# Windowed attention in score tiles of 64 queries of two heads, with block-diagonal Q

## The edit

A score tile now has 64 queries of each of two heads as its 128 weight columns, stored block-diagonally (QX; zeros in the rows of the other head), and streams an 80-key window of a K that is no longer padded (KT). A step has four such matmuls in two banks, each put between projection matmuls. Two tiles of 64 keys are transposed together (two transposes of 128 columns), the last 16 keys of each window are picked by a matmul with a 32-column selection, and VectorE spreads them over four blocks with a factor that is one or zero (`quarter`). The evacuation of K is now one VectorE copy, that of Q is shared by VectorE and ScalarE, one head each. The end rows of V are 60 copies of 16 x 512 instead of 56 of 16 x 256.

```diff
-KWIN = 144
+SUB = 64
+SUBS = OWN // SUB
+KWIN = SUB + 2 * HALO
+ENDQ = SUB - 2 * HALO
...
-QUERIES = 2 * KWIN
+PAIR = 2 * KWIN
...
+    tends = banks[5][:, 128:160]
...
+    def pt_part(g, par):
+
+        rows = slice(64 * par, 64 * par + 64)
+        return (pt(g)[rows, :].rearrange("p (i r c) -> p i r c", r=2, c=128)[:, :, par, :],
+                tbank[rows, 0:256].rearrange("p (i c) -> p i c", c=128))
+
+    def pt_end(g):
+
+        return ptail[:, (g % 2) * 128:(g % 2 + 1) * 128]
...
+    def q_copy(gg, h2):
+        ph, gi = divmod(gg, 5)
+        c0, wd = groups[gi][1:]
+        k0 = (c0 - HALO) // SUB
+        return (qx(ph)[h2 * 64:h2 * 64 + 64, k0:k0 + wd // SUB, h2, :],
+                qkbanks[gg % 3][h2 * 64:h2 * 64 + 64, 0:wd].rearrange("p (k c) -> p k c", c=SUB))
...
-                    g_.tensor_mul(pu(r_), ts3(r_)[:, :, 0:128],
-                                  rtotal(r_)[:, :, None].broadcast_to([128, 4, 128])).then_inc(normed, 1)
+                    g_.tensor_mul(pu(r_).rearrange("p (u c) -> p u c", c=SUB), ts3(r_)[:, :, 0:SUB],
+                                  rtotal(r_)[:, :, None].broadcast_to([128, 4, SUB])).then_inc(normed, 1)
...
-                t.matmul(sbanks[i][:, 0:QUERIES], qt(ph)[:, 128 * b:128 * b + 128],
-                         ktz(ph)[:, :, 128 * b:128 * b + KWIN], start=True, stop=True).then_inc(score_mm, 1)
...
+                last = t.matmul(sbanks[i][:, u * KWIN:(u + 1) * KWIN], qx(ph)[:, k, :, :].rearrange("p h c -> p (h c)"),
+                                kt(ph)[:, SUB * k:SUB * k + KWIN], start=True, stop=True)
+                if u == 1:
+                    last.then_inc(score_mm, 1)
...
-                for u in range(4):
-                    t.transpose(tbank[:, u * 128:u * 128 + 128], pu(g)[:, u, :], ident[:])
-                last = t.transpose(tbank[:, 512:640], p_ends(g), rolled[:])
-                last.then_inc(p_tr, 1)
+                    t.wait_ge(ends_ev, g)
+                for i in range(2):
+                    t.transpose(tbank[:, i * 128:i * 128 + 128], pu(g)[:, i * 128:i * 128 + 128], ident[:])
+                t.matmul(tends, p_ends(g), endsel[:], start=True, stop=True).then_inc(p_tr, 1)
...
                 t.wait_ge(p_ev, g + 1)
+                t.wait_ge(ends_ev, g + 1)
...
-                last = t.matmul(obank[:].rearrange("p (u c) -> p u c", c=128)[:, :, 112:128], Vt4[:, ph, g % 4, :],
-                                ptail[:, (g % 2) * 64:(g % 2) * 64 + 64], start=False, stop=True)
+                last = t.matmul(obank[:].rearrange("p (u c) -> p u c", c=SUB)[:, :, ENDQ:SUB], Vt4[:, ph, g % 4, :],
+                                pt_end(g), start=False, stop=True)
...
-                between(0)
+                between(0, 4)
                 if step(g):
-                    scores(g, 0)
-                between(1)
-                between(2)
+                    scores(g, 0, 0)
+                between(4, 5)
                 if step(g):
-                    scores(g, 1)
-                between(3)
+                    scores(g, 0, 1)
+                between(5, 14)
+                if step(g):
+                    scores(g, 1, 0)
+                between(14, 15)
+                if step(g):
+                    scores(g, 1, 1)
+                between(15, 20)
                 if step(h):
                     values(h)
...
-                    s.copy(pt(h), tbank[:, 0:512])
-                    for i in range(2):
-                        last = s.copy(pt_end(h, i), tbank[64 * i:64 * i + 64, 512:528][:, None, :].broadcast_to([64, 2, 16]))
+                    for par in range(2):
+                        dst, src = pt_part(h, par)
+                        last = s.copy(dst, src)
                     last.then_inc(p_ev, 1)
...
-                    v.tensor_copy(ktz(ph)[0:64, 0, c0:c0 + wd], qkbanks[gg % 3][0:64, 0:wd]).then_inc(k_evv, 1)
+                    v.tensor_copy(kt(ph)[:, c0:c0 + wd], qkbanks[gg % 3][:, 0:wd]).then_inc(k_ev, 1)
                 else:
-                    v.tensor_copy(qt(ph)[:, c0 - 8:c0 - 8 + wd], qkbanks[gg % 3][:, 0:wd]).then_inc(q_ev, 1)
+                    dst, src = q_copy(gg, 0)
+                    v.tensor_copy(dst, src).then_inc(q_evv, 1)
...
+                if step(e):
+                    v.wait_ge(p_ev, e + 1)
+                    if e >= 2:
+                        v.wait_ge(o_mm, e - 1)
+                    v.tensor_mul(pt_end(e).rearrange("p (u c) -> p u c", c=32), tends[:, None, :].broadcast_to([128, 4, 32]),
+                                 quarter[:, :, None].broadcast_to([128, 4, 32])).then_inc(ends_ev, 1)
```

More of the change, by code:

```diff
@@ L22 @@
 TOK = OWN + 2 * HALO
-KWIN = 144
+SUB = 64
+SUBS = OWN // SUB
+KWIN = SUB + 2 * HALO
+ENDQ = SUB - 2 * HALO
 KG = 347
-SW = NT * KWIN
-PSTEP = 5 * 128
+SW = SUBS * KWIN
+PSTEP = 3 * 128
 NEG = -1.0e30
@@ L96, in build_program @@
     ident = place("identb", 128, BF16, at_small)
-    rolled = place("rolledb", 128, BF16, at_small + 256)
+    endsel = place("endselb", 32, BF16, at_small + 256)
     tst = place("tst", NT * 16, F32, at_small + 512)
@@ L124, in build_program @@
     Vt = place("Vt", 16 * 4 * 128, BF16, at_f + 24576)
[L125 to L133, removed]
+    KT = place("KT", 2 * TOK, BF16, at_f + 40960)
+    QX = place("QX", 2 * 2 * OWN, BF16, at_f + 45120)
+    tstrip = place("tstrip", 12 * KWIN, F32, at_f + 53312)
+    pstrip = place("pstrip", 2 * PSTEP, BF16, at_f + 57152)
+    ptbuf = place("ptbuf", 8 * 128, BF16, at_f + 58688)
+    ptail = place("ptail", 2 * 128, BF16, at_f + 60736)
+    maskm = place("maskm", SW, BF16, at_f + 61248)
+    maskb = place("maskb", SW, BF16, at_f + 63808)
+    quarter = place("quarter", 4, F32, at_f + 66368)
+    vhal = place("vhal", NB, F32, at_f + 66944, rows=64)
     lnw = place("lnw", D, BF16, at_f + 8192)
@@ L209, in v_evac, with v_end @@
         return (VTOK4[:, 4 * ng:4 * ng + 4, vt, :], vbanks[n % 4][:].rearrange("p (h c) -> p h c", c=128))
-    def v_end(ng, b, h2):
-        p0 = 32 * (2 * (b % 2) + h2)
-        return Vt4[p0:p0 + 16, 4 * ng:4 * ng + 4, b // 2, 64 * h2:64 * h2 + 64]
+    def v_end(ng, k):
+        p0 = 32 * (k % 4)
+        return Vt4[p0:p0 + 16, 4 * ng:4 * ng + 4, k // 4, :]
     def v_by_dve(n):
@@ L231, in build_program @@
     group_mm = sem("qk_group_mm")
-    q_ev = sem("q_evacuated")
-    k_evv = sem("k_evacuated_v")
-    k_evs = sem("k_evacuated_s")
+    q_evv = sem("q_evacuated_v")
+    q_evs = sem("q_evacuated_s")
+    k_ev = sem("k_evacuated")
     mask_in = [sem("maskm_in"), sem("maskb_in")]
@@ L244, in build_program @@
     p_ev = sem("p_evacuated")
+    ends_ev = sem("p_ends_evacuated")
     o_mm = sem("o_mm")
@@ L256, in wslot, with qx, kt @@
         return wbf[:, (n % 4) * D:(n % 4 + 1) * D]
[L258 to L262, removed]
+    def qx(ph):
+        return QX[:, (ph % 2) * 2 * OWN:(ph % 2 + 1) * 2 * OWN].rearrange("p (k h c) -> p k h c", h=2, c=SUB)
+    def kt(ph):
+        return KT[:, (ph % 2) * TOK:(ph % 2 + 1) * TOK]
     def ts(g):
@@ L270, in pu @@
     def pu(g):
-        return pstrip[:, (g % 2) * PSTEP:(g % 2) * PSTEP + 512].rearrange("p (u c) -> p u c", c=128)
+        return pstrip[:, (g % 2) * PSTEP:(g % 2) * PSTEP + 256]
     def p_ends(g):
-        return pstrip[:, (g % 2) * PSTEP + 512:(g % 2 + 1) * PSTEP]
+        return pstrip[:, (g % 2) * PSTEP + 256:(g % 2 + 1) * PSTEP]
     def pt(g):
         return ptbuf[:, (g % 2) * 512:(g % 2 + 1) * 512]
-    def pt_end(g, i):
-        return ptail[64 * i:64 * i + 64, (g % 2) * 64 + 32 * i:(g % 2) * 64 + 32 * i + 32].rearrange(
-            "p (h c) -> p h c", c=16)
-    def window(mask_, g, i):
-        b = 2 * (g % 4) + i
-        return mask_[:, b * KWIN:(b + 1) * KWIN][:, None, :].broadcast_to([128, 2, KWIN])
+    def pt_part(g, par):
[4 more added lines that the diff above has]
+        return ptail[:, (g % 2) * 128:(g % 2 + 1) * 128]
+    def window(mask_, g, i):
+        k0 = 4 * (g % 4) + 2 * i
+        return mask_[:, k0 * KWIN:(k0 + 2) * KWIN].rearrange("p (u c) -> p u c", c=KWIN)
+    def q_copy(gg, h2):
[4 more added lines that the diff above has]
+                qkbanks[gg % 3][h2 * 64:h2 * 64 + 64, 0:wd].rearrange("p (k c) -> p k c", c=SUB))
     def neg_max(g):
@@ L304, in o_out @@
         return (attnT[h2 * 64:h2 * 64 + 64, ph * OWN + 256 * i:ph * OWN + 256 * i + 256]
-                .rearrange("p (b c) -> p b c", c=128),
-                obank[h2 * 64:h2 * 64 + 64, :].rearrange("p (b h c) -> p b h c", h=2, c=128)[:, :, h2, :])
+                .rearrange("p (b c) -> p b c", c=SUB),
+                obank[h2 * 64:h2 * 64 + 64, :].rearrange("p (b h c) -> p b h c", h=2, c=SUB)[:, :, h2, :])
     def fw_strip(i):
@@ L509, in _ @@
                 ng, vt = V_ITEMS[n]
-                if 1 <= vt < 8:
+                if vt < 8:
                     g_.wait_ge(*v_evacuated(n))
-                    for h2 in range(2):
```

(95 more changed lines are left out.)

## The computation

```python
qkv = (x @ qkv_w.T).reshape(Bb, Nn, 3, H, hd).transpose(2, 0, 3, 1, 4)   # H = 32, hd = 64
q, k, v = (qkv[0], qkv[1], qkv[2])
attn = jnp.einsum('bhnd,bhmd->bhnm', q, k) * scale
m = _local_mask(WINDOW, Nn)            # j >= i - 8 and j < i + 8
attn = jnp.where(m != 0.0, attn * m, -jnp.inf)
attn = jax.nn.softmax(attn, axis=-1)
out = jnp.einsum('bhnm,bhmd->bhnd', attn, v)
...
x = x + _layernorm(_L0_attn_ref(_layernorm(x), ...))     # with the output projection
x = x + _layernorm(_L0_ffn_ref(_layernorm(x), ...))      # sign(weight) matmul, scaled
```

## Where the time went without the edit

| | before |
|---|---|
| time, median of 3 runs | 663.6 us (663.52 to 663.73) |
| profiled execution, span of the slowest core | 661.5 us (cores 658.1 to 661.5) |
| TensorE busy | 621.4 us, 94% |
| VectorE, ScalarE, GpSimd busy | 412.8, 340.2, 244.2 us |
| share of the chain that ended last: TensorE, DMA | 81%, 10% |

### One profiled run, no edit

The page is one execution under the profiler, slowest core; times in us unless marked ns, Lnnn a source line. Parts: engine busy times, 40 slices in busy tenths (PEclk is TensorE's granted clock), DMA queues, the critical chain, the costliest instruction groups (busy, mean ns, idle before and its releaser), DMA issues.

```text
span 661.5 us, 12799 instructions; the slowest of 8 cores (658.1 to 661.5 us)
## 1 busy us (share of the span) xinstructions
PE 621.4 (94%) x3664; PEld 330.6 (50%) x3664; DVE 412.8 (62%) x798; ACT 340.2 (51%) x1016; POOL 244.2 (37%) x394
## 2 busy tenths in 40 slices
PE   0799999999999999999999999899999999999990
PEld 0544444445666666666666666444444444444440
DVE  5975100203667777777777777532888884776766
ACT  3352000101778888888888888812544341424344
POOL 6112132122766777766676776700010010000000
PEclk9999999999999999999999999999999999999996
DMA  7999959920346666565566663795768869547465
GB/s 218 266 242 228 159 90 154 169 49 1 65 96 122 118 121 125 127 128 129 128 128 123 123 125 82 128 162 167 212 191 240 202 191 355 126 127 221 161 174 207
DMA packets 35028, 102.24 MB, mean 155 GB/s; under 512 B 18946, under 2 KB 18946, under 8 KB 28674
## 3 DMA queue, kind: packets, MB, share of 16 engines
q0 software_dynamic: 10944, 67.11, 45.2%
q1 hardware_dynamic: 24018, 34.31, 20.8%
HBM read 114.00 MB, written 16.78 MB: 198 GB/s over the span
## 4 chain that ended last, share of the span: by engine, by line
PE 81%; DMA 10%; DVE 3%; issue 2%; ACT 2%; POOL 0%; DVEq 0%; ACTq 0%; POOLq 0%
PE bank L631 33%; PE bank L700 26%; PE bank L592 14%; DMA xbuf<-x_shard 5%; DMA Wp<-proj_wt 5%; PE bank L647 2%; PE bank L655 2%; PE bank L668 2%; ACT junk L919 1%; DVE bnst L963 1%; ACT fbuf L925 1%; PE bank L608 1%; DVE fbuf L1103 1%; PE bank L656 0%; DVE fbuf L1204 0%
## 5 line engine op out<-in xcount | busy, mean ns | idle before, releaser
L631 PE MATMUL bank<-lnT,wbf 128*128 128x512 bf16 (+2 forms) x1280 | 248.4, 338 | 0.0
L631 PEld LDWEIGHTS bank<-lnT,wbf 128*128 128x128 bf16 x1280 | 122.8, 98 | 83.6
L893 ACT ACTIVATE tstrip<-tstrip,soft 128x144 f32<-128x144 f32 x256 | 103.0, 403 | 37.4 <-DVE soft L1083 36.5
L478 POOL TENSOR_TENSOR tstrip<-tstrip,maskb 128x288 f32<-128x288 f32 x128 | 93.3, 730 | 75.0 <-DVE tstrip L1006 74.8
L700 PE MATMUL bank<-Wp,attnT 128*128 128x512 bf16 x512 | 112.9, 379 | 1.5 <-DMA Wp<-proj_wt 1.0
L592 PE MATMUL bank<-vwbf,lnT 128*128 128x512 bf16 x512 | 112.9, 381 | 0.0
L700 PE MATMUL bank<-Wf,attnT 128*128 128x512 fp8e4 x512 | 110.7, 379 | 0.0
L1006 DVE TENSOR_TENSOR tstrip<-bank,maskm 128x288 f32<-128x288 f32 x128 | 58.1, 454 | 49.5 <-PE bank L647 48.0
L700 PEld LDWEIGHTS bank<-Wf,attnT 128*128 128x128 bf16 x512 | 50.1, 98 | 60.4
L700 PEld LDWEIGHTS bank<-Wp,attnT 128*128 128x128 bf16 x512 | 49.6, 98 | 60.5 <-issue 2.4
L592 PEld LDWEIGHTS bank<-vwbf,lnT 128*128 128x128 bf16 x512 | 49.9, 98 | 59.4 <-issue 1.4
(11 more groups left out here) (109 smaller groups left out, 683.8 us busy)
## 6 DMA issues: line engine op xcount, KB each, us to landing
fwstage<-ffn_wt SPq DMA_DIRECT2D x32, 512.0 KB, 6.5
wbf<-qk_strips POOLq DMA_DIRECT2D x32, 512.0 KB, 6.7
xbuf<-x_shard POOLq DMA_DIRECT2D x8, 1024.0 KB, 17.6
Wp<-proj_wt POOLq DMA_DIRECT2D x4, 2048.0 KB, 33.7
xre<-x_shard POOLq DMA_DIRECT2D x8, 1024.0 KB, 8.1
y_scratch<-abuf POOLq DMA_DIRECT2D x8, 1024.0 KB, 5.0
ybuf<-y_scratch SPq DMA_DIRECT2D x8, 1024.0 KB, 8.3
out<-fbuf POOLq DMA_DIRECT2D x7, 1024.0 KB, 10.1
```

Source lines behind the costliest of these rows:

```text
L478: g_.tensor_add(ts3(g)[:, 2 * i:2 * i + 2, :], ts3(g)[:, 2 * i:2 * i + 2, :], window(maskb, g, i)).then_inc(biased, 1)
L631: last = t.matmul(qkbanks[gg % 3][:, 0:wd], wslot(2 * ph + is_k)[:, kc * 128:(kc + 1) * 128], lnT[:, kc * TOK + c0:kc * TOK + c0 + wd], st ...
L893: last = s.activation(ts3(m)[:, u, :], ts3(m)[:, u, :], AF.Exp, bias=neg_max(m)[:, u:u + 1], accum_out=total(m)[:, u:u + 1])
```

## On the chip

New time over old: 0.9785, so faster.

The changed kernel takes 649.34 us (649.07 to 649.88) against 663.66 us: a ratio of 0.9785 with a 95% interval of 0.9773 to 0.9797, that is 14.3 us less, 13.5 to 15.1. The forecast was 650.8 us, 649.0 to 655.5.

The account below looks back on a forecast made before the run. The prediction took TensorE to be the limit in the attention stage, busy for 20.00 of 20 us. From 663.6 us it took 13.6 for columns no longer streamed and added back 0.8, giving 650.8 us, range 649.0 to 655.5.

Parts of the forecast that it names:

- The main cause: Attention stage: TensorE, busy 20.00 of 20 us, is the limit, and streaming fewer columns there saves 13.6 us.
- The price of a column: TensorE in the attention stage: 0.42 ns per streamed column, with no floor seen for short matmuls; 13.6 us in all.
- The term taken back: Attention steps: 0.8 us returned because a 32-column matmul would need 13 ns, shorter than any seen; 13 ns x 58.
- The upper side of the range: Attention scores: a floor of some 20 ns more for each of four 80-column scores, 4.9 us, up to 655.5 us.
- The way to the other side: Ends through ScalarE, then VectorE: TensorE waiting 0.3 us in 58 steps, 17.4 us, gives 668 us; chance of slower 0.04.
- The term for the attention steps: Steps before the last projection group ends: 13.6 us saved in columns, less 0.8 us for the 32-column matmul.
- the last six steps give nothing: Behind the last projection group: no gain, as what follows waits for projection weights, 32.63 us, and moves forward whole.

## Looking back

### Why the prediction was right, and where it was off

**The main cause, as forecast.** The change made the kernel 14.3 us faster (663.66 to 649.34 us), and 12.9 us of that are columns (elements of the moving operand, which TensorE streams one behind the other) that it no longer streams in the attention stage. The stage, from the first to the last projection matmul, went from 268.9 to 256.0 us, on every core to 0.1 us. With 29504 columns put back into the scores and transposes of the changed kernel (it streams 32320 fewer than the kernel before) and nothing else, the stage was 268.5 us and the time 662.66 us, a ratio of 0.999 to the kernel before. With the lighter tiles of VectorE, GpSimd and ScalarE alone in the kernel before, the stage was still 268.9 us and the ratio 1.0005. So the lighter work of the other engines is worth nothing here, and their load was not the limit: TensorE was busy for 20.00 of 20 us in both kernels, at a granted clock of 1.00.

**The price of a column.** The prediction took 0.42 ns for each column, from ten 512-column matmuls in 2.16 us, for short matmuls too, and got 13.6 us for 32320 columns. It held: with 144 instead of 80 columns in a score the stage grew by 6.0 us for 14656 columns, 0.41 ns each. Two transposes of 128 columns took 0.11 us (301.43 to 301.54), 0.055 us each or 0.43 ns a column, though each has weights of its own. The Trainium skill, "TensorE: Matmul & The Clock Gate", section "Back-to-back issue gap", gives about 81 ns at 128 columns and 131 ns at 512 for streams in which each matmul loads its weights; the traces here, with 55 ns and 216 ns, differ, and the measurement decides.

**The term taken back.** The prediction returned 0.8 us for the 32-column matmul that gathers the ends (the last 16 keys of each window), on the guess that it would need 0.027 us, as the 64-column one before, and not 0.013. Over the stage, 13.6 us of columns less the measured 12.9 us leave 0.7 us. The trace has 0.03 us from the start of this matmul to the next one (301.54 to 301.57). The period of four steps points the same way: 4 x 544 columns at 0.42 ns are 0.91 us, and it fell from 17.07 to 16.20 or 0.87 us; the missing 0.04 us is 0.01 us in each step. No run changed this matmul alone. That a matmul's start-to-start time does not fall below about 25 ns, at 32 columns too, stands in the Trainium skill, "TensorE: Matmul & The Clock Gate", section "Wait — 56ns, not 53.3ns?"; the 0.03 us here agree, as far as two digits show it.

**The upper side of the range.** It allowed 20 ns more for each 80-column score, 4.9 us in all. No such extra time showed: from a score's start to the next matmul's is 0.03 us (302.62 to 302.65), 80 x 0.42 ns, and with the two scores of a bank put next to each other, without a projection matmul between them, the stage took 256.2 us against 256.0. So in these runs the loads of the weights stayed hidden behind streams of 80 columns.

**The way to the other side.** The fear was that the ends, which now go through ScalarE and then VectorE before the values, make TensorE wait 0.3 us in each step. On core 1 they make it wait twice, 1.9 us together, both behind the last projection matmul. Within the stage VectorE had finished the ends well before: on the slowest core it wrote them from 302.94 to 303.22 us, and the values that read them started at 304.70.

**Where it was off.** The forecast was 650.8 us, 1.5 us too slow. The term for the attention steps was right: 12.8 us forecast, 12.9 measured. The next step, that the last six steps give nothing because what follows waits for the projection weights, held on the cores that set the time. On the slowest core of each profile the last matmul of the output projection starts 120.7 us (before) and 120.8 us (after) after the last attention projection, while TensorE's wait for the weights in between went from 1.0 to 1.6 us. Where no such wait shows, on core 3, it is 119.6 us before and 119.0 after, so 0.6 us are kept there; but core 3 was not the slowest core in either profile, and nothing shows that these 0.6 us reach the measured time.

The 1.4 us of the gain that lie outside the stage have no cause shown. They are of the size by which the numbers move without the change: the interval of the gain reaches from 13.5 to 15.1 us, the spans of the slowest cores of the two profiles differ by 13.3 us only (661.5 and 648.2), and the kernel before, run again later, took 663.16 us and not 663.66. One part that moves lies behind TensorE's last matmul: from the start of that to the core's end is 12.6 to 15.8 us among the cores of both profiles, with means over the cores of 14.5 before and 13.6 after, but also 13.6 in the kernel before with the lighter tiles alone.

### What to carry to other kernels

Where the rows show one engine busy for the whole of a stage, price a change by what it takes from that engine alone, here in streamed columns at the rate of its longest matmuls, and check the sum against the period of the chain's returning piece. Making the other engines' tiles smaller was worth nothing here, though GpSimd lost 4.2 of its 14.3 us in 20. Matmuls kept the price of a column down to 80 columns, with the weight loads hidden behind them, so four scores of 80 columns in place of two of 288 cost their columns and no more. The number of matmuls in a step besides its projections was ten in both kernels; with two transposes more in each step and the wide scores, the stage grew by 12.5 us for 29504 columns, again 0.42 ns each.

### What the runs showed of the hardware

That two matmuls of 80 columns run back to back without showing the load of 128 x 128 weights between them was not certain beforehand: a load is 98 ns on record, and yet it took 0.07 to 0.08 us from the start of the first of two such scores to the start of the matmul behind them. At 32 columns the time from start to start was 0.03 us, more than the 0.013 us of its columns.
